# A vision block on eight cores: its front in plain fp32 products, with the steps between keys and projection reordered

**Profile.** The page is one execution under the profiler, slowest core; times in us unless marked ns, Lnnn a source line. Parts: engine busy times, 40 slices in busy tenths (PEclk is TensorE's granted clock), DMA queues, the critical chain, the costliest instruction groups (busy, mean ns, idle before and its releaser), DMA issues.

```text
span 107.0 us, 1993 instructions; the slowest of 8 cores (103.8 to 107.0 us)
## 1 busy us (share of the span) xinstructions
PE 96.9 (91%) x695; PEld 85.2 (80%) x695; DVE 78.6 (73%) x199; ACT 66.9 (63%) x147; POOL 33.2 (31%) x45
## 2 busy tenths in 40 slices
PE   6975549999999799899999999999999999999970
PEld 2433249788855677799989999999999999999960
DVE  0356996806899789560599999999999999544451
ACT  5004523307999367670677999989999996547300
POOL 1007938004665993466994000400000000000000
PEclk9999955799999999999999999999999999999999
DMA  3989999999999950000000000000000000000002
GB/s 80 161 222 305 230 402 276 348 325 331 337 355 346 337 224 0 0 0 0 6 0 0 0 0 0 0 0 6 3 0 0 0 6 0 0 0 0 0 28 89
DMA packets 3392, 11.81 MB, mean 110 GB/s; under 512 B 872, under 2 KB 1592, under 8 KB 2744
## 3 DMA queue, kind: packets, MB, share of 16 engines
q1 hardware_dynamic: 3384, 11.71, 35.0%
HBM read 11.39 MB, written 0.31 MB: 109 GB/s over the span
## 4 chain that ended last, share of the span: by engine, by line
PE 69%; DVE 17%; DMA 6%; SPq 2%; ACT 2%; issue 1%; DVEq 0%; ACTq 0%
PE ps L417 33%; PE ps L645 24%; DMA xl_raw<-xl 6%; PE ps L482 4%; DVE xl_lo L875 4%; DVE z_own L976 2%; PE ps L423 2%; DVE att_lo L1007 2%; PE ps L408 2%; PE ps L431 2%; DVE conv L993 1%; SPq L379 1%; DVE conv L999 1%; DVE z_inv L974 1%; DVE k_cube L930 1%
## 5 line engine op out<-in xcount | busy, mean ns | idle before, releaser
L833 ACT ACTIVATE gel<-u,b_sb 128x304 f32<-128x304 f32 x32 | 17.6, 549 | 6.7 <-DVE u L1052 6.7
L720 ACT ACTIVATE w_hi<-w_raw 128x512 fp32r<-128x512 f32 x36 | 21.4, 621 | 0.5 <-DMA w_raw<-w_pieces 0.5
L1052 DVE TENSOR_TENSOR u<-ps,r_bc 128x304 f32<-128x304 f32 x32 | 15.2, 479 | 6.9 <-PE ps L645 4.5
L645 PE MATMUL ps<-x_hi,w_hi 128*128 128x304 f32 x64 | 19.6, 306 | 0.0
L417 PE MATMUL ps<-g_hi,w_hi 128*128 128x304 f32 x64 | 19.5, 304 | 0.1
L417 PE MATMUL ps<-g_lo,w_hi 128*128 128x304 f32 x64 | 19.3, 302 | 0.0
L417 PE MATMUL ps<-g_hi,w_lo 128*128 128x304 f32 x64 | 19.3, 302 | 0.0
L645 PE MATMUL ps<-x_lo,w_hi 128*128 128x304 f32 x64 | 19.3, 304 | 0.0
L645 PE MATMUL ps<-x_hi,w_lo 128*128 128x304 f32 x64 | 19.2, 301 | 0.0
L1133 DVE TENSOR_TENSOR g_lo<-gel,g_hi 128x304 fp32r<-128x304 f32 x32 | 16.6, 519 | 1.2 <-ACT g_hi L837 1.2
L837 ACT ACTIVATE g_hi<-u,b_sb 128x304 fp32r<-128x304 f32 x32 | 17.2, 538 | 0.0
(11 more groups left out here) (150 smaller groups left out, 162.6 us busy)
## 6 DMA issues: line engine op xcount, KB each, us to landing
w_raw<-w_pieces SPq DMA_DIRECT2D x3, 2048.0 KB, 23.6
w_raw<-w_pieces SPq DMA_DIRECT2D x2, 1024.0 KB, 11.1
xl_raw<-xl SPq DMA_DIRECT2D x5, 272.0 KB, 5.8
w_raw<-w_pieces SPq DMA_DIRECT2D x4, 256.0 KB, 8.4
out<-out_sb SPq DMA_DIRECT2D x2, 152.0 KB, 1.8
xl_raw<-xl SPq DMA_DIRECT2D x1, 144.0 KB, 2.8
xl_raw<-xl SPq DMA_DIRECT2D x1, 128.0 KB, 2.3
con_sb<-consts SPq DMA_DIRECT2D x1, 115.0 KB, 8.4
```

The costliest lines, as they stand in the source:

```text
L645: mm = pe.matmul(ps[:, HID_BANKS[m % HBUF], 0:TOK], w, x[:, k, :], start=(start and n == parts[0]), stop=(stop and n == parts[-1]))
L720: act.activation(w_hi[:, m, :], w_raw[:, m, :], ACT.Copy).then_inc(w_hi_ok, 1)
L833: act.activation(gel[:, m % GBUF, :], u[:, m % UBUF, :], ACT.Gelu, bias=b1_sb[:, m:m + 1]).then_inc(gelu_ok, 1)
L1052: dve.tensor_tensor(u[:, m % UBUF, :], ps[:, HID_BANKS[m % HBUF], 0:TOK], r_bc[:, :], ALU.mult).then_inc(u_ok, 1)
```

**Starting point.**

| | us |
|---|---|
| time, median of 3 | 107.09 (106.72 to 114.9) |
| span of the profiled execution, core 0, the slowest | 107.0 |
| spans of the eight cores in it | 103.8 to 107.0 |
| PE busy | 96.9 (91%) |
| VectorE (DVE) busy | 78.6 (73%) |
| ScalarE (ACT) busy | 66.9 (63%) |
| GpSimd (POOL) busy | 33.2 (31%) |

**Reference program.**

```python
h = einsum('bnf,df->bnd', patches(x), W_lin) + b_lin          # 768 pixels -> 256
h = concat([cls_tok, concat([class_token, h]) + pos])          # 38 tokens an image
n = layernorm(h)
q, k, v = split(n @ w_qkv.T)                                   # 16 heads of 16
q = norm_last((norm_last(relu(q) + 1e-6)) ** 3)                # the same for k
kv = einsum('bhnd,bhne->bhde', k, v)
z = 1 / (einsum('bhnd,bhd->bhn', q, k.sum(2)) + 1e-6)
o = einsum('bhnd,bhde,bhn->bhne', q, kv, z)
h = h + (o + conv3_over_tokens(o)) @ w_proj.T + b_proj
f = layernorm(h)
y = sum over 8 experts of gelu(f @ w1[e] + b1[e]) @ w2[e] + b2[e]
h = h + y * norm_g(f)                                          # a factor for each token
```

**Patch.** The splits of pixels, keys, values, queries and projection go, each three-part product becoming one fp32 product. The square root of the variance moves from GpSimd's power to ScalarE, as do the masked copies of the inverses and the centring of the projection's weights; the weights are loaded as keys, queries, values, projection; values are computed between the keys and later; the means of pixels and projection are summed by four groups of 32 columns and joined by one matmul in the expert layer.

```diff
-LOADS = [1, 1, 1, 1, 4, 4, 8, 8, 8]
+LOADS = [1, 1, 2, 4, 8, 8, 8]
-WARM = {"start": 7, "split": 5, "tokens": 13, "outputs": 1}
-HI_AFTER = {"values": 7, "outputs": 2, "norm": 1}
+WARM = {"start": 7, "slices": 4, "tokens": 4}
+HI_AFTER = {"values": 3, "outputs": 2, "norm": 1}
-POOL_FIRST = 4
-LO_LATE = 2
+POOL_FIRST = 5
+LO_LATE = 4
+MEAN_AT = 6
...
 # TensorE
-                    if j < 0:
-                        mm = pe.matmul(ps_patch[:, mt, :], xl_raw[:, i, cols], xl_raw[:, i, 0:PTOK],
-                                       start=(i == 0), stop=False)
-                    else:
-                        mm = split_product(ps_patch[:, mt, :], [x[:, j, cols] for x in (xl_hi, xl_lo)],
-                                           [x[:, j, 0:PTOK] for x in (xl_hi, xl_lo)], False, i == PKT - 1)
+                    mm = pe.matmul(ps_patch[:, mt, :], xl_raw[:, i, cols], xl_raw[:, i, 0:PTOK],
+                                   start=(i == 0), stop=(i == PKT - 1))
...
+            def group_rows(n):
+                g = n % GROUPS
+                return ps[32 * g:32 * g + 32, 3, 0:TOK]
             def mean_of_pixels(slices):
                 for k in slices:
-                    pe.matmul(by_image(ps_m)[:, :, 2:SEQ], lin_mean[:, k:k + 1].to_broadcast([128, 128]),
+                    pe.matmul(by_image(group_rows(k))[:, :, 2:SEQ], lin_share[:, k:k + 1].to_broadcast([128, 32]),
                               by_image(xl_raw[:, k, 0:PTOK]), start=False, stop=False, skip_group_check=True)
+            def keys(t):
+                for k in range(KT):
+                    mm = pe.matmul(ps[0:TT, K_BANKS[t], 0:D], hc_flat[:, k, toks[t]], w_raw[:, k, 0:D],
+                                   start=(k == 0), stop=(k == KT - 1))
+                mm.then_inc(k_ps, 1)
+            def values(t):
...
+            keep_clock(WARM["tokens"], bank=7)
+            pe.wait_ge(hc_ok, KT)
+            keys(0)
+            pe.wait_ge(sq_sum, 1)
+            variance(ps_var1, var_ps)
+            pe.matmul(ps_s, mean_w[:, :], sq[:, 0, :], start=True, stop=True).then_inc(s_ps, 1)
+            keys(1)
+            pe.wait_ge(k_relu_ok, 1)
+            values(0)
...
+                    mm = pe.matmul(ps_q[:, mt, :], w_raw[:, W_Q, cols], hc_flat[:, k, :],
+                                   start=(k == 0), stop=(k == KT - 1))
...
+            keys(2)
+            kv_product(0)
+            pe.wait_ge(q_pos_ok, 1)
+            values(1)
+            pe.wait_ge(q_pos_ok, KT)
+            values(2)
+            kv_product(1)
+            denominator_products(0)
+            kv_product(2)
+            spread_inverses(0)
+            denominator_products(1)
+            mean_of_pixels(range(0, GROUPS))
+            outputs(0)
+            spread_inverses(1)
+            denominator_products(2)
+            outputs(1)
+            mean_of_pixels(range(GROUPS, PKT))
+            spread_inverses(2)
+            for k in range(KT):
+                pe.matmul(ps_proj[:, k, :], ident, hc_flat[:, k, :], start=True, stop=False, skip_group_check=True)
+            outputs(2)
+            projection(0, 1, False)
+            projection(2, 2, True)
...
+                if m == MEAN_AT:
+                    pe.wait_ge(mean_ok, 1)
+                    pe.matmul(ps_m, mean_w[:, :], mean_sb[:, :], start=True, stop=True).then_inc(m_ps, 1)
 # ScalarE
+            act.dma_start(vec_sb[:, :, :], vecs).then_inc(ld_vec, 16)
+            act.activation(scratch[:, :], blank[:, 0:1], ACT.Sqrt)
...
             k_relu(0)
+            deviation(s1[:, :], ps_var1, ATT_EPS ** 2, var_bias[0:TT, 1:2], s1_ok)
+            deviation(sd[:, :], ps_var1, 1.0, var_bias[0:TT, 0:1], sd_ok)
             k_square(0)
-            values(0)
+            deviation(row_bc[:, :], ps_s, ATT_EPS ** 2, var_bias[:, 1:2], s_ok)
             k_relu(1)
             k_square(1)
+            values(0)
+            q_square(0)
+            q_square(1)
             k_relu(2)
+            k_square(2)
             values(1)
+            for k in range(KT):
+                act.activation(by_half[:, k, :], by_half[:, k, :], ACT.Identity,
+                               bias=proj_neg[:, k:k + 1]).then_inc(proj_c_ok, 1)
             values(2)
-            split_hi(W_PROJ)
+            act.activation(scratch[:, :], blank[:, 0:1], ACT.Gelu)
             split_next(HI_AFTER["values"])
...
+            own_inverses(0)
+            own_inverses(1)
             middle(0)
+            own_inverses(2)
             middle(1)
-            attention_hi(0)
             middle(2)
-            attention_hi(1)
-            attention_hi(2)
             split_next(HI_AFTER["outputs"])
...
-                if m >= LO_LATE:
-                    split_next(1)
+                split_next(1)
 # VectorE
-                dve.tensor_tensor(z_own[0:rows, t, 0:n, :], ...)
-            attention_lo(0)
-            attention_lo(2)
 # GpSimd
-            pool.tensor_tensor(sd[:, :], var_e[:, 0, :], half[:, :], ALU.pow).then_inc(sd_ok, 1)
```

More of the change, by code:

```diff
@@ L99 @@
 GATE_STEPS = 14
+GROUPS = 4
 def load_of(m):
@@ L151, in vit_block @@
         mean_w = sb("mean_w", [128, 128])
-        ident_r = sb("ident_r", [128, 128], F32R)
-        half = sb("half", [TT, NT])
         neg_half = sb("neg_half", [TT, NT])
+        var_bias = sb("var_bias", [128, 2])
         fixed = sb("fixed", [128, KT, SEQ + 1])
@@ L240, in vit_block @@
         ld_pix0 = sem("ld_pix0")
+        ld_k = sem("ld_k")
+        ld_q = sem("ld_q")
+        ld_v = sem("ld_v")
+        ld_p = sem("ld_p")
         ld_w = [sem(f"ld_w{i}") for i in range(len(LOADS))]
@@ L260, in vit_block @@
         lin_c_ok = sem("lin_c_ok")
[L261 to L266, removed]
+        lin_share_ok = sem("lin_share_ok")
+        table_sums = sem("table_sums")
+        table_copies = sem("table_copies")
         fixed_ps = sem("fixed_ps")
@@ L285, in vit_block @@
         ones_v = sem("ones_v")
-        kv_ps = sem("kv_ps")
+        k_ps = sem("k_ps")
+        v_ps = sem("v_ps")
         k_relu_ok = sem("k_relu_ok")
@@ L379, in _ @@
                     sp.dma_start(xl_raw[:, i, :], xl[:, i, :]).then_inc(ld_x[i], 16)
-                if i == VECS_AFTER:
-                    sp.dma_start(vec_sb[:, :, :], vecs).then_inc(ld_vec, 16)
-            first = 0
+            keys, values = (w_pieces[:, 0:KT, i * D:i * D + D] for i in range(2))
+            sp.dma_start(w_raw[:, 0:KT, 0:D], keys).then_inc(ld_k, 16)
+            sp.dma_start(w_raw[:, W_Q, :], w_pieces[:, W_Q, :]).then_inc(ld_q, 16)
+            sp.dma_start(w_raw[:, 0:KT, D:2 * D], values).then_inc(ld_v, 16)
+            sp.dma_start(con_sb[:, :], consts).then_inc(ld_con, 16)
+            sp.dma_start(w_raw[:, W_PROJ, :], w_pieces[:, W_PROJ, :]).then_inc(ld_p, 16)
+            first = ATT_PIECES
             for i, n in enumerate(LOADS):
@@ L425, in broadcast, with variance @@
                 mm.then_inc(done, 1)
-            def variance(dst, halves, done):
+            def variance(dst, done):
                 for t in range(NT):
-                    for k in range(halves):
-                        mm = pe.matmul(dst[:, t:t + 1], sq[:, k, toks[t]], mean_w[:, 0:1],
-                                       start=(k == 0), stop=(k == halves - 1))
+                    mm = pe.matmul(dst[:, t:t + 1], sq[:, 0, toks[t]], mean_w[:, 0:1], start=True, stop=True)
                 mm.then_inc(done, 1)
@@ L438, in _ @@
             for i in range(PKT):
+                if i == 1:
+                    keep_clock(WARM["slices"], bank=7)
                 pe.wait_ge(lin_c_ok, i + 1)
@@ L476, in keys_values_part @@
[L476 to L488, removed]
@@ L491, in _ @@
[L491 to L504, removed]
@@ L505, in _, with mean_of_projection @@
[L505 to L513, removed]
+            def mean_of_projection():
+                pe.wait_ge(proj_share_ok, 1)
+                for k in range(KT):
+                    mm = pe.matmul(group_rows(PKT + k), proj_share[:, k:k + 1].to_broadcast([128, 32]),
+                                   conv[:, k, :], start=False, stop=True, skip_group_check=True)
+                mm.then_inc(mean_ps, 1)
@@ L516, in _ @@
                     cols = slice(k * D + mt * 128, k * D + mt * 128 + 128)
-                    mm = split_product(ps_q[:, mt, :], [x[:, W_Q, cols] for x in (w_hi, w_lo)],
-                                       (x_hi[:, k, :], x_lo[:, k, :]), k == 0, k == KT - 1)
+                    mm = pe.matmul(ps_q[:, mt, :], w_raw[:, W_Q, cols], hc_flat[:, k, :],
+                                   start=(k == 0), stop=(k == KT - 1))
                 mm.then_inc(q_ps, 1)
+            keys(2)
             def kv_product(t):
+                pe.wait_ge(k_norm_ok, t + 1)
+                pe.wait_ge(v_ok, t + 1)
+                if t == 0:
+                    pe.wait_ge(ones_v, 2)
+                    pe.wait_ge(s1_ok, 1)
+                if t == 1:
+                    pe.wait_ge(s_ok, 1)
                 for k in range(KT):
```

(225 more changed lines are left out.)

115 lines of the change are left out of this document (50 added, 65 removed).

**After the run.** Run time went up by 6.7%.

The kernel became slower: 114.72 us median (114.24 to 114.78, 4 runs), against 108.89 us (4 runs, 106.72 to 114.9) for the kernel before on the same chip. The ratio is 1.067, 95% interval 1.059 to 1.076. Ratios here leave out the executions in which cores ran at a lower clock than the others and the time came out longer for it, so they are not the quotients of these medians. The profiled core is core 5, span 112.9 us; the eight spans are 110.3 to 112.9.

A forecast was written before the change was run, and what follows sets the result against it. It took handing over, not throughput, to bound the 46 us ahead of the expert layer, whose gapless matmuls bound the rest. Sum: 107.1 - 7 - 3 - 2 + 3 + 1.5 = 99.6 us; predicted 99.5, range 97.0 to 102.7.

The forecast's parts named there:

- The patch product ends near 12.3 us, 7 us sooner: Front: with the hi/lo split of the last three slices gone, the patch product ends near 12.3 instead of 19.4 us.
- keys to queries take 3 us less: From patch product to q_pos: keys, values and queries no longer wait for x_hi and x_lo; about 3 us less.
- two fp32 products where it had six: Chain from patch product to q_pos: TensorE needs two fp32 products instead of six, within the saving of about 3 us.
- About 2 us less behind q_pos: Behind q_pos: the copies and subtractions of att_hi and att_lo leave the chain, about 2 us less.
- 3 us back for ScalarE's order: ScalarE does copies, roots, centring, table load, splits and masked inverses in one order; estimated to give 3 us back.
- the other side: If ScalarE's order delays the inverses some 6 us more than counted and TensorE falls to half clock, 108 us.
- About 1.5 us in the expert layer: Expert layer: six pieces split at its start instead of ten, and two extra fp32 mean steps, return about 1.5 us.

**Why the prediction was wrong.**

Forecast: 99.5 us (range 97.0 to 102.7), faster, with a chance of 0.03 for slower. Measured: 114.72 us, slower by 6.7% (interval 5.9 to 7.6%).

**Main cause.** While ScalarE loads the Gelu table (1.28 us) and splits three weight pieces (1.56 us) ahead of the masked inverses, TensorE waits 3.0 us; its granted clock falls from 1.00 to 0.50 (2.4 to 1.2 GHz) and stays there from 30 to 45 us, although TensorE is 99% busy in that stretch, so that the plain fp32 products of attention and projection run at half speed. With 24 matmuls of zeros put into that wait and nothing else changed, the clock stayed at 1.00 there on all eight cores, the stage from the last q_pos (the queries' positive part) to the first x_hi (the high part with which the expert layer starts) shrank by 5.8 us, and the kernel took 109.28 us instead of 114.72. The second cause is that the product which joins the mean's four column groups waits 2.0 us in TensorE's list, early in the expert layer, for a copy that ScalarE makes behind four gelu steps. With that copy made earlier alone the kernel took 111.62 us. With both edits it took 105.40, 1.6% faster than the kernel before (interval 1.2 to 2.0%).

Point by point, as the prediction put it:

- *The patch product ends near 12.3 us, 7 us sooner, and keys to queries take 3 us less.* The 3 us came; the 7 were too many. On core 4, which kept its clock before, the patch product moved from 16.3 to 13.2 us, and the way from there to the last q_pos shrank by 3.4 us. Over all cores the last q_pos came at 20.6 us where it had come at 26.8 (medians), 6.2 us sooner. The 7 us were read on core 0, the slowest, as 3.86 us of handing over and 4.66 us of products at half clock. The 3.86 us are a single subtraction, which took a fraction of that on core 4 (first row core 0, second core 4):

```profile
10.69 3.93 DVE L875 TENSOR_TENSOR xl_lo<-xl_raw,xl_hi 128x256 fp32r<-128x256 f32 x1
10.76 1.02 DVE L875 TENSOR_TENSOR xl_lo<-xl_raw,xl_hi 128x256 fp32r<-128x256 f32 x1
```

  The same instruction took 0.4 to 1.4 us everywhere else on the eight cores; why it was so long once is not known. Nor did the last centring of a slice of weights end near 10.8 us: on core 0 it began at 15.0, behind that subtraction. After the change it ended at 11.9 us on core 5, and the product 1.8 us later, since TensorE had five slices to work through without a gap: 4.85 us, 0.49 for one product. The 528 ns that the prediction took for one product is the length of one of its two instructions.
- *TensorE needs "two fp32 products where it had six", counted as a saving.* TensorE's time went the other way. At full clock the queries took 1.69 us in twelve split products on core 4 before, and 2.05 us in four fp32 ones after, on core 5. The row before:

```profile
24.92 1.69 PE ps L417 x12
```

  That is 0.51 us for one fp32 product of 304 columns, against 3 x 0.14 for the split. So what was won did not come from these products; the waits for high and low parts are what went with the change.
- *About 2 us less behind q_pos, 3 us back for ScalarE's order.* TensorE's wait of 3.0 us has the size that was forecast for ScalarE's order, but its price has not. This is the step that failed: **the wait was entered in the sum at its own length, and the half clock that it brings on was left to a case on the other side.** From q_pos to x_hi the kernel took 24.8 us (15.2 before) where the sum had about 16. Of the 9.6 us lost, 5.8 are the clock (zeros put in the wait) and about 1.5 the order itself (17.5 us on the three cores that kept the clock with the table load and splits moved behind the first inverses). The remaining 2.3 were not isolated. Dearer fp32 products are a likely part: with the clock held, the ones that add the residual (identity) and project stand in the chain with 1.22 and 2.15 us, where the sixteen split products before come to about 2.2 us at 0.14 each (an estimate from the measured length of one).
- *About 1.5 us in the expert layer, for splits and the mean's products.* It was 3.2 us, and 4.6 on cores whose clock fell once more. Of the 3.2 us, 2.3 vanish when ScalarE makes the copy of the mean's sums earlier. The prediction counted the joining product's work, but not that it stands in TensorE's list behind a copy far down in ScalarE's. Without that wait the layer costs 0.9 us more than before, inside what was allowed for it.
- *The other side: if ScalarE's order is 6 us worse than counted, TensorE falls to half clock and the kernel ends at 108 us.* The mechanism was named, with a condition far too strict: a wait of 3.0 us, as counted, was enough.

The kernel before could have told it. Its cores 0 and 4 from 10 to 15 us:

```profile
10.00:15.00 5.00, 1.93 (x10) 1.13 (x11) 4.93 (x5) 2.04 (x5) 4.34 (x8) 0.81 1.00 293
10.00:15.00 5.00, 3.52 (x21) 2.53 (x21) 4.93 (x8) 3.75 (x9) 5.00 (x9) 1.00 1.01 338
```

On core 0 TensorE stood for 2.5 us at a stretch, behind the long subtraction, the clock was 0.51 in the five us behind, and the core ended 3.2 us after core 4, whose clock stayed at 1.00. Of these, about 1.9 us are the clock, by an estimate from the traces: 18 split products at 0.24 us each, against 0.13 on core 4.

The Trainium skill, "TensorE: Matmul & The Clock Gate", section "HAM oscillation — how this bites in real kernels", describes bursts of matmuls that run at half clock because a wait for data, of about 3 to 5 us, stands ahead of each. The trace agrees as far as the fall goes: 0.50 behind a wait of 3.0 us, 1.00 with the wait filled.

**What to carry to other kernels.**

Price a new wait of TensorE twice: by its length, and by the work behind it at half clock until the clock returns. Here 3.0 us of waiting cost 5.8 us beyond the wait itself. Before work moves to another engine, walk that engine's list up to the semaphore that TensorE waits on: a table load, a split or a copy that fits by busy share (ScalarE was busy 60% of the span) can still stand in the wrong place. And fewer matmuls are not less matmul time: measure a plain fp32 product beside the split ones before counting it as a saving.

**What the runs showed of the hardware.**

- A busy TensorE did not always get the clock back soon. On core 5 of the changed kernel it was busy 4.9 to 5.0 us in each window of 5, until 39 us mostly with small products and then with those of the identity and the projection, and the clock stayed at 0.50 from 30 to 45 us. With zeros put into the wait ahead of them the same products ran at 1.00 throughout. Behind the second hole, among the split products of the expert layer, the same core had 0.50 from 60 to 62 us and 1.00 again from 63 on. In the kernel before, core 0 fell to 0.51 and was at 1.00 again from 20 us on. No run isolates what sort of products brings it back.
- With ScalarE's table load and splits moved behind the first inverses, a wait of 1.2 us among small products stood ahead of the fall on five cores and did no harm on three, in one execution of one program.
- Products of one column group each do run side by side. This is TensorE's timeline on core 5 of that same run, at full clock, with the first four pixel means (a product shows as two instructions; one is in a row of its own):

```profile
27.60 0.43 PE L462 MATMUL ps<-xl_raw,lin_share 128*32 128x288 f32 x1
...
27.64 0.66 PE L462 MATMUL ps<-xl_raw,lin_share 128*32 128x288 f32 x7
```

  All four end within 0.7 us. A single one, over all columns, took 0.75 us on core 4 of the kernel before, and four in a row would take about 1.9 us, an estimate from the patch product's 0.49 us each. The Trainium skill, "TensorEngine Tiling (Array Packing)", section "Theoretical Speedup", gives up to 4x for a side of 32 or less; the trace agrees.
- ScalarE's table load is 1.28 us, and the next activation follows 0.01 us behind it. The Trainium skill, "ScalarE: Activation LUTs", section "What ACT_TABLE_LOAD costs", puts the whole switch at 2.66 us with a drain; no such drain shows at this place, and the measured 1.28 us decides.
